# First score maxima of the 64-dimension attention moved into the end of the rope attention

## The chip, the cores and the metric

The kernel runs on the 8 cores of one Trainium2 chip. Each core computes 2 of the 16 batches by itself, and the program is the same on all. The metric is the device time of one execution in microseconds, that of the slowest core. Engines are named TensorE (PE in the rows), VectorE (DVE), ScalarE (ACT), GpSimd (POOL) and SyncE (SP, which issues transfers).

## The reference, cut to what matters

Two decoder layers on x (16 x 256 x 128) with a context of 1601 rows. Each step is a residual with a layer norm behind it:

```
x = _layernorm(x + _L0_attn_ref(...))       # rope attention, 16 heads of 8
x = _layernorm(x + _L0_xattn_ref(x, ctx))   # 16 heads of 64 over 1601 keys: "wide"
x = _layernorm(x + _L0_ffn_ref(...))
x = _layernorm(x + _L1_attn_ref(...))       # "chunked", 16 heads of 8
x = _layernorm(x + _L1_xattn_ref(x, ctx))   # "cross", 16 heads of 8 over 1601 keys
x = _layernorm(x + _L1_ffn_ref(...))        # switch of 8 experts

q = (x @ Wq).reshape(B, N, HEADS, DIM_HEAD).transpose(0, 2, 1, 3)        # in _L0_xattn_ref
sim = jnp.einsum('bhid,bhjd->bhij', q, k) * scale
attn = jax.nn.softmax(sim, axis=-1)
out = jnp.einsum('bhij,bhjd->bhid', attn, v)
```

The softmax is computed with each query's own maximum over the 1601 keys, which has to be known before the exponentials.

## The kernel before, in words

The stages rope, wide, chunked, cross and experts each stand in an `nc.Block()`. Within a block every engine has its own instruction list, ordered by semaphores. At a block's end all engines meet before any goes on.

The wide stage goes through the heads in pairs, 8 pairs a batch (index p, or G over both batches). A pair has two passes over the keys. In the first, TensorE makes scores with queries on the partitions: 16 chunks a pair (2 heads, 2 query tiles, 4 parts of 400 or 401 keys), alternating between two PSUM banks, and VectorE takes the maximum of each chunk (`scores` and `maxima`; L1470 and L1700). From the 16 part maxima VectorE makes two fp16 columns of MX, high and low part of minus the maximum (L1704, L1707, L1710). TensorE transposes MX (`max_rows`, L1478), and VectorE copies the rows into the other half of Q2 (`add_max`, L1718). In the second pass TensorE makes transposed scores, with K1 and Q1 (high halves) and with K2 and Q2 (the low parts and the rows of the maximum): `scoresT`, L1491 and L1492. ScalarE takes their exponentials (L1612), and TensorE weighs the values (L1504). Before a pair's transposed scores SyncE copies its high key halves from K1 into K2 (`copy_high`, L1446). The maxima of later pairs run beside the second pass of earlier ones; only those of the first pair stand alone.

Work of the next stage is put beside the stage before it. Keys and values of wide are made beside the rope attention. The units of its end (`post`) are a list, and each engine goes through it in that order, each doing its own part of a unit:

- `("beside", (-1, ("X",)))`: x of batch 0 turned for the wide stage (L390, L404).
- `("beside", (-1, ("Q", p)))`, p = 0, 1, 2: the first three pairs' queries. TensorE multiplies (L395), ScalarE writes the high half into Q1 (L409), VectorE writes the low half into Q2 (L435) and the high half's copy into Q1 (L436), two instructions of each, and frees the bank.
- `("FG", 0)`: last four heads of rope divided by their sums (L1065, L1228, L1231). `("EO",)`: the output turned (L1071, ScalarE L1157). `("EW",)`: output product (L1078), on VectorE bias, residual and statistics (L1239 to L147), on GpSimd the root (L1187). `("EN",)`: normalisation of x (L1249).

Units that use a shared PSUM bank get one of three in turn (`plan.add`); a unit has to wait until the last user of its bank has freed it. At the end of chunked, the order is written out by hand, and there the first maxima of cross already stand in it: kinds `"first"` (a chunk) and `"turn"` (the rows of the maximum), passed as `Following`. The ends of wide and chunked are such, that of rope is not.

Of the kernel before, what the change touches and what calls it, by code (L numbers as in the profile page):

```python
# [22 lines left out]
QT = S // 128  # L23
# [858 lines left out]
def attention8(k, kind, w, made, rows, beside=None, also=None, prologue_made=False, first_made=False, following=None):  # L882
# [23 lines left out]
    NO_BANK = ("EL", "EN", "A", "first", "turn_x")  # L906
# [32 lines left out]
    def bank_uses(b, us):  # L939

        return [(beside.phase, *u[1]) if u[0] == "beside" else (u[1], -1, u[2]) if u[0] == "turn" else (kind, b, u) for u in us
                if u[0] not in NO_BANK and not (u[0] == "beside" and u[1][1][0] in "WZ")]

# [12 lines left out]
    plan.add(bank_uses(NB, post), (0, 1) if following else banks)  # L956
# [5 lines left out]
    with ExitStack() as c:  # L962
# [33 lines left out]
        with nc.Block() as block:  # L996
            @block.sync
            def _(sp):
# [23 lines left out]
                if beside and beside.last:  # L1022
                    made.wait_made(sp)
                    beside.made.load(sp)
                    sp.wait_ge(t_full, NG * STEPS)
                    for g in range(beside.made.groups):
                        beside.made.spread(sp, 0, g)
                if also:
                    for n in range(NG, 2 * NG):
                        also.sync(sp, n)  # L1030

            @block.tensor
            def _(pe):
# [48 lines left out]
                def unit(b, par, u, g):  # L1082
                    if u[0] == "beside":
# [52 lines left out]
            def _(act):  # L1136
# [15 lines left out]
                def unit(b, u):  # L1152
                    if u[0] == "beside":
                        beside.act(act, *u[1])
                    elif u[0] == "EO":
                        take(act, b, u)
                        nc.scalar.activation(OT[:], M(b, u)[:, 0:S], ACT.Copy).then_inc(freed(b, u), 1)  # L1157
                    elif u[0] not in ("A", "MT", "FG", "EW", "EL", "EN", "first", "turn", "turn_x"):
                        made.act(act, b, u)
# [63 lines left out]
            def _(dve):  # L1223
# [46 lines left out]
                def body(b, par):  # L1270
                    for g in range(NG):
                        for u in units(b, g, True):
# [6 lines left out]
                            elif u[0] in ("FG", "EW", "EL", "EN"):  # L1279
                                end(b, b - 1, (g - 1) % 4, u)  # L1280
                            elif u[0] == "turn_x":
                                also.split_x(dve)
                            elif u[0] != "EO":
                                made.dve(dve, b, u)

                over_batches(body)
                for u in post:
                    if u[0] == "beside":
# [9 lines left out]
def wide_attention(k, w, made, later, later_rows):  # L1298
# [13 lines left out]
    cuts = [NK * c // 4 for c in range(5)]  # L1312
    CA = HB * QT * 4
    AB = len(SCORE_BANKS)
    back = [AB if i >= AB else CA - max(j for j in range(CA) if j % AB == i) + i for i in range(CA)]
# [41 lines left out]
    plan.add(bank_uses(-1, [("MT", 7)]), banks)  # L1357
# [5 lines left out]

    def chunk_of(ch):

        return ch // (QT * 4), ch // 4 % QT, ch % 4
# [28 lines left out]
    with ExitStack() as cx:  # L1395
# [17 lines left out]
        MX = sb("MX", [128, QT, 128], F16)  # L1413
        mpart = sb("mpart", [128, QT, HB, 4])
        mfull = sb("mfull", [128, QT, HB])
# [10 lines left out]
        s_full, s_free = sem("scores_full"), sem("scores_maxed")  # L1426
        t_full, e_done, pv_done = sem("scoresT_full"), sem("exp_done"), sem("pv_done")
        p_summed, d_summed = sem("exps_summed"), sem("exps_summed_by_vector")
        mx_ready, ot_ready = sem("max_ready"), sem("oT_ready")
        k2_ready = [sem(f"k2_ready{i}") for i in range(2)]  # L1430
        x1_ready, x2_ready, ve_ready, rstd_ready = sem("x1_ready"), sem("x2_ready"), sem("var_ready"), sem("rstd_ready")

        with nc.Block() as block:
            @block.sync
            def _(sp):
                def copy_high(G):

                    b, p = G // NP, G % NP
                    sp.wait_ge(made.hi_ready, b * 32 + p * 4 + 4)
                    if G < 2:  # L1440
                        sp.wait_ge(k2_set, G + 1)
                    if due((G - 1) * KT):
                        sp.wait_ge(t_full, (G - 1) * KT)
                    for i in range(HB):
                        r = slice(i * DQ, (i + 1) * DQ)
                        sp.dma_start(K2[r, p % 2, i, :], K1[r, p % 4, i, :]).then_inc(k2_ready[p % 2], 16)  # L1446

                for G in range(2):
                    copy_high(G)
# [3 lines left out]
                for G in range(2, NB * NP):  # L1453
                    copy_high(G)
# [4 lines left out]
            def _(pe):  # L1459
                def scores(G, p, ch, at, bt):  # L1460

                    n = G * CA + ch
                    if ch == 0:
                        after(pe, at, ("Q", p))
                        after(pe, -1 if bt == 0 and p < 4 else at, ("K", p, 3, bt))
                    if due(n + 1 - back[ch]):
                        pe.wait_ge(s_free, n + 1 - back[ch])
                    i, t, part = chunk_of(ch)
                    a, z = cuts[part], cuts[part + 1]
                    nc.tensor.matmul(k.ps[:, SCORE_BANKS[ch % AB], 0:z - a], Q1[:, p % 4, i, t * 128:t * 128 + 128], K1[:, p % 4, i, a:z],  # L1470
                                     start=True, stop=True, skip_group_check=True).then_inc(s_full, 1)

                def max_rows(b, G, u):

                    pe.wait_ge(mx_ready, G + 1)
                    begin(pe, b, u)
                    for t in range(QT):
                        last = nc.tensor.transpose(M(b, u)[:, t * 64:t * 64 + 64].bitcast(F16), MX[:, t, :], ident16[:])  # L1478
                    last.then_inc(filled(b, u), 1)

                def scoresT(b, G, p, t):
                    n = G * KT + t
                    if t == 0:
                        after(pe, b if p else b - 1, ("MT", (p - 1) % 8))
                        pe.wait_ge(k2_ready[p % 2], (G // 2 + 1) * 32)
# [73 lines left out]
                def unit(b, p, u):  # L1559
# [4 lines left out]
                    elif u[0] == "A":  # L1564
                        q = p + u[1]
                        scores(b * 8 + q, q % 8, u[2], -1 if b == 0 and q < 3 else b if p else b - 1, b if q < 8 else b + 1)
                    elif u[0] == "MT":
                        max_rows(b, b * 8 + p + 1, u)
# [123 lines left out]
            def _(dve):  # L1692
                def maxima(G, ch):
                    n = G * CA + ch
                    if ch == 0:
                        if due(G):
                            dve.wait_ge(mx_ready, G)
                    dve.wait_ge(s_full, n + 1)
                    i, t, part = chunk_of(ch)
                    nc.vector.tensor_reduce(mpart[:, t, 1 - i, part:part + 1], k.ps[:, SCORE_BANKS[ch % AB], 0:cuts[part + 1] - cuts[part]],  # L1700
                                            AX.X, ALU.max).then_inc(s_free, 1)
                    if ch == CA - 1:
                        dve.drain()
                        nc.vector.tensor_reduce(mfull[:], mpart[:], AX.X, ALU.max)  # L1704
                        cols = MX[:].rearrange("p t (i s) -> p t i s", s=DQ)
                        dve.drain()
                        nc.vector.scalar_tensor_tensor(out=cols[:, :, :, 0], in0=mfull[:], scalar=-1.0,  # L1707
                                                       in1=k.zero[:].unsqueeze(2).to_broadcast([128, QT, HB]), op0=ALU.mult, op1=ALU.add)
                        dve.drain()
                        nc.vector.scalar_tensor_tensor(out=cols[:, :, :, 1], in0=mfull[:], scalar=-1.0, in1=cols[:, :, :, 0],  # L1710
                                                       op0=ALU.mult, op1=ALU.subtract).then_inc(mx_ready, 1)

                def add_max(b, p, u):

                    take(dve, b, u)
                    for i in range(HB):
                        o = slice((1 - i) * DQ, (2 - i) * DQ)
                        nc.vector.tensor_copy(Q2[o, p % 4, i, :], M(b, u)[o, 0:S // 2].bitcast(F16))  # L1718
                    dve.drain().then_inc(freed(b, u), 1)  # L1719

# [50 lines left out]
                def unit(b, p, u):  # L1771
                    if u[0] == "beside":
                        later.dve(dve, -1, u[1])
                    elif u[0] == "A":
                        maxima(b * 8 + p + u[1], u[2])
                    elif u[0] == "MT":
                        add_max(b, (p + 1) % 8, u)
# [381 lines left out]
def decoder(nc, ins, out):  # L2159
    with ExitStack() as c:  # L2160
# [9 lines left out]
        with ExitStack() as cw:  # L2170
# [10 lines left out]
            made[NEXT_CONTEXT_AT:NEXT_CONTEXT_AT] = [(0, u) for u in turned + [("Z",)]]  # L2181
            with ExitStack() as cr:
                operands8 = attention8_operands(k, cr, "rope", of("rope"))
                attention8(k, "rope", of("rope"), operands8, attention8_rows(k, cr, "rope", operands8), beside=Beside(
                    "wide", made, operands, early=20, last=[(-1, ("X",))] + [(-1, ("Q", p)) for p in range(3)],
                    before_act=load_context, before_pool=operands.set_queries, after_sync=context.load_next))
            wide_attention(k, wide, operands, chunked, chunked_rows)
# [155 lines left out]
```

## Time and profile before

The median of 3 runs is 862.04 us (861.26 to 863.37). The profiled execution:

| | |
|---|---|
| its device time | 864.03 us |
| span of the slowest core (core 6) | 862.2 us |
| spans of all cores | 852.7 to 862.2 us |
| TensorE busy | 736.4 us (85%) |
| VectorE busy | 640.6 us (74%) |
| ScalarE busy | 483.3 us (56%) |
| GpSimd busy | 412.7 us (48%) |
| mean granted TensorE clock, core 6 | 0.951 |

The device time holds the span and 1.83 us around it. Busy shares are means over the whole program. Times in rows are counted from the start of the core's span. A granted clock of 1.00 is TensorE's full 2.4 GHz, 0.50 is 1.2 GHz; a value between is a mean over a stretch that holds both.

### The profile page before, as it was taken

How to read it: one execution, taken by the hardware profiler on the slowest of the kernel's cores; microseconds unless marked ns; L12 is line 12 of the kernel's file. 1: busy time of each engine (PE TensorE's matmuls, PEld its weight loads, DVE VectorE, ACT ScalarE, POOL GpSimd, SP SyncE). 2: the span in 40 equal slices, each digit the busy share in tenths (PEclk: the TensorE clock that was granted, in tenths of full speed). 3: DMA queues.
4: the chain of work that ended last, by engine and by line, in shares of the span. 5: the costliest groups of instructions: out<-in, count | busy, mean ns of one | idle time of the engine just before them, and what ended most of it. 6: DMA issues, size and time to landing. Idle time of an engine off the chain costs nothing. (4 is left out here: it accounts for less than half of the span.)

```text
span 862.2 us, 16125 instructions; the slowest of 8 cores (852.7 to 862.2 us)
## 1 busy us (share of the span) xinstructions
PE 736.4 (85%) x5684; PEld 361.9 (42%) x5684; DVE 640.6 (74%) x1359; ACT 483.3 (56%) x910; POOL 412.7 (48%) x358
## 2 busy tenths in 40 slices
PE   1777875888888999999978996886799999999896
PEld 1433431344444555655545664442233333332443
DVE  2667867678888888788887777887887888881445
ACT  1235671345556666566654421663477777676785
POOL 4713350466666666576667682522432226300463
PEclk9979996899999999999999996998899999998899
DMA  6010104000000000000001001100010002000000
GB/s 183 10 41 7 32 1 113 1 20 20 20 20 20 21 20 21 20 20 21 20 2 29 12 15 39 26 2 13 2 33 29 29 29 72 28 2 1 1 1 13
DMA packets 20045, 21.69 MB, mean 25 GB/s; under 512 B 5076, under 2 KB 14038, under 8 KB 19966
## 3 DMA queue, kind: packets, MB, share of 16 engines
q1 hardware_dynamic: 18048, 18.81, 8.2%
q10 hardware_dynamic: 1918, 1.87, 0.8%
q8 instruction: 45, 0.74, 0.4%
q14 instruction: 34, 0.28, 0.1%
HBM read 12.27 MB, written 0.26 MB: 15 GB/s over the span
## 5 line engine op out<-in xcount | busy, mean ns | idle before, releaser
L1661 POOL TENSOR_TENSOR wide_acc<-wide_acc,exps 128x512 f32<-128x512 f32 (+1 forms) x164 | 209.8, 1279 | 88.3 <-ACT exps L1612 75.7
L1142 ACT ACTIVATE exps<-banks 128x512 f32<-128x512 f32 (+1 forms) x272 | 154.1, 597 | 91.0 <-PE banks L1041 89.1
L1612 ACT ACTIVATE exps<-banks 128x512 f32<-128x512 f32 (+1 forms) x208 | 122.2, 597 | 118.0 <-PE banks L1492 107.6
L1700 DVE TENSOR_REDUCE wide_mpart<-banks 128x1 f32<-128x400 f32 (+1 forms) x256 | 138.2, 571 | 47.5 <-PE banks L1470 35.9
L839 DVE TENSOR_REDUCE cross_mpart<-banks 128x1 f32<-128x400 f32 (+1 forms) x256 | 132.6, 568 | 28.3 <-PE banks L815 24.6
L1470 PE MATMUL banks<-keys,wide_Q 128*128 128x400 f16 (+1 forms) x256 | 84.9, 354 | 31.6 <-DVE wide_mpart L1700 23.1
L1504 PE MATMUL banks<-exps,values 128*64 128x256 f32 (+1 forms) x832 | 111.8, 393 | 0.0
L1491 PE MATMUL banks<-wide_Q,keys 128*128 128x256 f16 (+1 forms) x416 | 102.9, 275 | 0.7 <-DVEq L1719 0.7
L1492 PE MATMUL banks<-wide_Q,wide_whole 128*128 128x256 f16 (+1 forms) x416 | 102.6, 275 | 0.0
L329 ACT ACTIVATE keys<-banks 64x512 f16<-64x512 f32 (+1 forms) x128 | 64.0, 500 | 46.6 <-PE banks L301 45.4
L815 PE MATMUL banks<-keys,queries_apart 128*128 128x400 f16 (+1 forms) x256 | 79.7, 348 | 8.2 <-DVE cross_mpart L839 5.9
L1041 PE MATMUL banks<-queries_apart,keys 128*128 128x512 f16 (+1 forms) x208 | 79.8, 392 | 6.0 <-ACT exps L1142 2.3
L353 DVE TENSOR_TENSOR keys<-banks,keys 64x512 f16<-64x512 f32 (+1 forms) x128 | 73.4, 574 | 13.7 <-ACTq L330 9.8
L504 POOL TENSOR_TENSOR keys<-cross_raw,cross_hi 128x512 f16<-128x512 f32 (+1 forms) x32 | 30.2, 946 | 97.2 <-ACT cross_hi L497 97.0
L1054 PE MATMUL banks<-exps,values 128*32 128x256 f32 (+1 forms) x832 | 68.6, 403 | 0.0
L1504 PEld LDWEIGHTS banks<-exps,values 128*64 128x64 f32 (+1 forms) x832 | 51.5, 137 | 36.7 <-issue 18.7
L1470 PEld LDWEIGHTS banks<-keys,wide_Q 128*128 128x128 f16 x256 | 23.5, 98 | 85.7 <-DVE wide_mpart L1700 57.1
L310 PE MATMUL banks<-wide_wv_parts,contextT 128*128 128x512 f16 (+1 forms) x156 | 43.5, 390 | 9.8 <-DVEq L1234 3.3
L1491 PEld LDWEIGHTS banks<-wide_Q,keys 128*128 128x128 f16 (+1 forms) x416 | 41.4, 100 | 19.0 <-ACT exps L1612 3.5
L815 PEld LDWEIGHTS banks<-keys,queries_apart 128*128 128x128 f16 x256 | 22.8, 99 | 60.9 <-DVE cross_mpart L839 46.3
L1492 PEld LDWEIGHTS banks<-wide_Q,wide_whole 128*128 128x128 f16 (+1 forms) x416 | 41.5, 100 | 16.1 <-issue 0.5
L333 ACT ACTIVATE values<-banks 128x512 f32<-128x512 f32 (+1 forms) x52 | 30.9, 595 | 27.7 <-PE banks L310 27.4
(243 smaller groups left out, 1132.3 us busy)
## 6 DMA issues: line engine op xcount, KB each, us to landing
wide_whole<-keys SPq DMA_DIRECT2D x32, 200.1 KB, 3.1
moe_whole<-in_moe_w SPq DMA_DIRECT2D x16, 256.0 KB, 3.1
wide_whole<-in_ctx ACTq DMA_DIRECT2D x1, 768.0 KB
wide_whole<-in_ctx SPq DMA_DIRECT2D x1, 768.0 KB
wide_whole<-in_wide_wk ACTq DMA_DIRECT2D x1, 512.0 KB, 6.2
wide_whole<-in_wide_wv ACTq DMA_DIRECT2D x1, 512.0 KB, 7.6
queries_apart<-room SPq DMA_DIRECT2D x32, 16.0 KB, 1.8
room<-in_wide_wq SPq DMA_DIRECT2D x1, 512.0 KB, 3.3
```

The lines of the kernel that those rows point to most:

```text
L353: nc.vector.tensor_tensor(K1[o, u[1] % 4, i, a:z], M(b, u)[r, 0:z - a], K1[r, u[1] % 4, i, a:z], ALU.subtract)
L815: last = nc.tensor.matmul(out[:, 0:z - a], QZ[:, par, 4 * g + j, t * 128:t * 128 + 128], KO[:, par, g, a:z], start=True, stop=True, skip_g ...
L839: nc.vector.tensor_reduce(mpart[:, t, j, part:part + 1], k.ps[:, score_banks[ch % AB], 0:cuts[part + 1] - cuts[part]], AX.X, ALU.max).then ...
L1041: nc.tensor.matmul(psB[0:kn[kt], i], KO[:, par, g, kt * 128:kt * 128 + kn[kt]], QZ[:, par, 4 * g + 2 * i:4 * g + 2 * i + 2, :], start=True ...
L1142: nc.scalar.activation(P[0:kn[kt], (g * STEPS + s) % 8].rearrange("p j q -> p (j q)"), psB[0:kn[kt], s % 2], ACT.Exp, scale=SCALE).then_in ...
L1470: nc.tensor.matmul(k.ps[:, SCORE_BANKS[ch % AB], 0:z - a], Q1[:, p % 4, i, t * 128:t * 128 + 128], K1[:, p % 4, i, a:z], start=True, stop= ...
L1491: nc.tensor.matmul(out, K1[:, p % 4, i, ks], Q1[:, p % 4, i, :], start=True, stop=False, skip_group_check=True)
L1492: last = nc.tensor.matmul(out, K2[:, p % 2, i, ks], Q2[:, p % 4, i, :], start=False, stop=True, skip_group_check=True)
L1504: last = nc.tensor.matmul(psO[i * DQ:(i + 1) * DQ, 0:S], V[0:kn[t], t, (2 * p + i) * DQ:(2 * p + i + 1) * DQ], P[0:kn[t], (p * KT + t) % 8 ...
L1612: nc.scalar.activation(P[0:kn[t], (p * KT + t) % 8].rearrange("k i q -> k (i q)"), psB[0:kn[t], (p * KT + t) % 2], ACT.Exp, scale=SCALE).t ...
L1661: nc.gpsimd.tensor_tensor(out[0:kn[t]], out[0:kn[t]], exps_of(p, t)[0:kn[t]], ALU.add).then_inc(p_summed, 1)
L1700: nc.vector.tensor_reduce(mpart[:, t, 1 - i, part:part + 1], k.ps[:, SCORE_BANKS[ch % AB], 0:cuts[part + 1] - cuts[part]], AX.X, ALU.max). ...
```

## The change

The functions of the wide stage's first pass (`scores`, `max_rows`, `maxima`, `add_max`, `copy_high`) and their buffers and semaphores are moved out of `wide_attention` into a new function `wide_rows`, unchanged, and its result is passed to the rope attention as `Following`. The rope attention's end gets a hand-written order. A query unit in it is split into `"ahead"` (TensorE's and ScalarE's part) and `"behind"` (VectorE's part). The first pair's copies into K2 and those of the second are issued at the end of rope's SyncE list, and MX is set to zero at the kernel's start. The wide block no longer begins with the first pair's maxima.

```diff
-    NO_BANK = ("EL", "EN", "A", "first", "turn_x")
+    NO_BANK = ("EL", "EN", "A", "first", "turn_x", "behind")
...
-    plan.add(bank_uses(NB, post), (0, 1) if following else banks)
+    plan.add(bank_uses(NB, post), (0, 1) if following and following.rows.phase == "cross" else banks)
...
+                    if rope and following:
+                        following.rows.first_copies(sp)
...
                 def unit(b, par, u, g):
-                    if u[0] == "beside":
+                    if u[0] in ("beside", "ahead"):
...
+                    if following:
+                        following.rows.set_max(dve)
                     dve.drain()
...
                 for u in post:
-                    if u[0] == "beside":
+                    if u[0] in ("beside", "behind"):
                         beside.dve(dve, *u[1])
...
+    def set_max(dve):
+        nc.vector.memset(MX[:], 0.0)
+
+    def first_copies(sp):
+        for G in range(2):
+            copy_high(sp, G)
+
+    rows = Named()
+    rows.first_scores = lambda pe, ch: scores(pe, 0, 0, ch, -1, 0)
+    rows.first_max_rows = lambda pe: max_rows(pe, -1, 0, ("MT", 7))
+    rows.first_maxima = lambda dve, ch: maxima(dve, 0, ch)
+    rows.first_add_max = lambda dve: add_max(dve, -1, 0, ("MT", 7))
...
-                for G in range(2):
-                    copy_high(G)
                 for t, src in loads:
...
-                for ch in range(CA):
-                    scores(0, 0, ch, -1, 0)
-                max_rows(-1, 0, ("MT", 7))
...
-                nc.vector.memset(MX[:], 0.0)
                 nc.vector.memset(ones[:], 1.0)
                 dve.drain().then_inc(started, 1)
-                for ch in range(CA):
-                    maxima(0, ch)
-                add_max(-1, 0, ("MT", 7))
...
+            rows = wide_rows(k, cw, operands)
             with ExitStack() as cr:
...
+                x_turned, chunks = ("beside", (-1, ("X",))), [("first", ch) for ch in range(rows.CA)]
+                q, q_low = [("ahead", (-1, ("Q", p))) for p in range(3)], [("behind", (-1, ("Q", p))) for p in range(3)]
+                order = [x_turned, ("FG", 0), q[0], ("EO",), q_low[0], ("EW",), q[1]] + chunks[:2] + [("EN",)] + chunks[2:4]
+                order += [q_low[1], q[2]] + chunks[4:] + [q_low[2], ("turn", "wide", ("MT", 7))]
+                following = Following(rows, order)
```

VectorE at the end of rope and the start of wide, before. `wide_Q1` and `wide_Q2` hold the queries, four rows are one query part; `UNCONDITIONAL_BRANCH` is the block's end:

```order
L1239 TENSOR_TENSOR rope_y<-banks,rope_bo 128x256
L1241 TENSOR_TENSOR rope_y<-rope_y,x 128x256
L142 BN_STATS rope_stats<-rope_y 128x6 x2
L145 BN_AGGR rope_mv<-rope_stats 128x2 x2
L147 TENSOR_SCALAR rope_ve<-rope_mv 128x2
L435 TENSOR_TENSOR wide_Q2<-banks,wide_Q1 64x256
L436 COPY wide_Q1<-wide_Q1 64x256
L435 TENSOR_TENSOR wide_Q2<-banks,wide_Q1 64x256
L436 COPY wide_Q1<-wide_Q1 64x256
L1249 TENSOR_SCALAR x<-rope_y,rope_mv,rope_rstd 128x128 x2
L996 UNCONDITIONAL_BRANCH
L1691 UNCONDITIONAL_BRANCH
```

Behind it stand two memsets, the 16 maxima of the first pair, the three small operations on MX and the two copies into Q2. Ahead of it stand query parts 0 and 1. In the changed kernel the same stretch, from the last statistics operation (line numbers of that kernel):

```order
L147 TENSOR_SCALAR rope_ve<-rope_mv 128x2
L1354 TENSOR_REDUCE wide_mpart<-banks 128x1 x2
L1251 TENSOR_SCALAR x<-rope_y,rope_mv,rope_rstd 128x128 x2
L1354 TENSOR_REDUCE wide_mpart<-banks 128x1 x2
L435 TENSOR_TENSOR wide_Q2<-banks,wide_Q1 64x256
L436 COPY wide_Q1<-wide_Q1 64x256
L435 TENSOR_TENSOR wide_Q2<-banks,wide_Q1 64x256
L436 COPY wide_Q1<-wide_Q1 64x256
L1354 TENSOR_REDUCE wide_mpart<-banks 128x1 x12
L1358 TENSOR_REDUCE wide_mfull<-wide_mpart 128x4
L1361 SCALAR_TENSOR_TENSOR wide_MX<-wide_mfull,zero 128x4
L1364 SCALAR_TENSOR_TENSOR wide_MX<-wide_mfull,wide_MX 128x4
```

All 16 maxima now stand ahead of the block's end, two of them ahead of the normalisation, and query part 1 has moved behind the output row. Query part 2, the two copies into Q2 and the block's end follow.

TensorE at the same place, before, from rope's last transposes to the transposes of MX; `room` holds x turned and the query weights, `keys` and `wide_Q` make the scores:

```order
L1071 MATMUL banks<-identity,rope_O 128x128 x2
L395 MATMUL banks<-room 128x256
L1078 MATMUL banks<-rope_wo,rope_OT 128x128 x2
L395 MATMUL banks<-room 128x256
L996 UNCONDITIONAL_BRANCH
L1458 UNCONDITIONAL_BRANCH
L1470 MATMUL banks<-keys,wide_Q 128x400 x3
```

and in the changed kernel:

```order
L1073 MATMUL banks<-identity,rope_O 128x128 x2
L1080 MATMUL banks<-rope_wo,rope_OT 128x128 x2
L395 MATMUL banks<-room 128x256
L1336 MATMUL banks<-keys,wide_Q 128x400 x3
L1336 MATMUL banks<-keys,wide_Q 128x401
L395 MATMUL banks<-room 128x256
L1336 MATMUL banks<-keys,wide_Q 128x400 x3
```

The output product has moved ahead of the second query unit, four score chunks ahead of the third, and the block's end behind the scores and the transposes of MX. ScalarE's and GpSimd's lists are the same as before.

## Rows read from the trace of the kernel before

**Rows 1.** Table of cores: span and mean granted clock.
```profile
core 6: 862.2 us, clock 0.951
core 7: 852.7 us, clock 0.961
```

**Rows 2.** Timeline, core 6, VectorE, end of rope: start, us, instruction, [idle before].
```profile
132.35 0.42 DVE L435 TENSOR_TENSOR wide_Q<-banks,wide_Q 64x256 f16<-64x256 f32 x1 [1.00 <-ACTq L410]
...
133.87 0.42 DVE L435 TENSOR_TENSOR wide_Q<-banks,wide_Q 64x256 f16<-64x256 f32 x1 [0.19 <-issue]
...
135.38 0.42 DVE L1239 TENSOR_TENSOR rope_y<-banks,rope_bo 128x256 f32<-128x256 f32 x1 [0.19 <-issue]
...
137.42 0.42 DVE L435 TENSOR_TENSOR wide_Q<-banks,wide_Q 64x256 f16<-64x256 f32 x1
...
138.87 0.60 DVE L1249 TENSOR_SCALAR x<-rope_y,rope_mv,rope_rstd 128x128 f32<-128x128 f32 x2
139.94 0.17 DVE L1755 MEMSET wide_MX<- 128x128 uint32 x1 [0.47 <-PEq L996]
```

**Rows 3.** Timeline, core 6, VectorE, start of wide.
```profile
140.56 9.35 DVE L1700 TENSOR_REDUCE wide_mpart<-banks 128x1 f32<-128x400 f32 x16 [0.38 <-PE banks L1470]
...
150.51 0.18 DVE L1710 SCALAR_TENSOR_TENSOR wide_MX<-wide_mfull,wide_MX 128x4 f16<-128x4 f32 x1
151.18 0.59 DVE L1718 COPY wide_Q<-banks 64x256 f16<-64x256 f16 x2 [0.49 <-PE banks L1478]
```

**Rows 4.** Timeline, core 6, TensorE, the same stretch.
```profile
133.85 0.68 PE L1078 MATMUL banks<-rope_wo,rope_OT 128*128 128x128 f32 x4 [1.55 <-DVEq L437]
...
134.37 0.60 PE L395 MATMUL banks<-room 128*128 128x256 f32 x2
...
140.03 0.83 PE L1470 MATMUL banks<-keys,wide_Q 128*128 128x400 f16 x2 [5.06 <-PEq L996]
...
151.85 0.39 PE L1491 MATMUL banks<-wide_Q,keys 128*128 128x256 f16 x1 [0.71 <-DVEq L1719]
```

**Rows 5.** Timeline, core 6, ScalarE and GpSimd at the end of rope.
```profile
132.30 0.38 ACT L1157 ACTIVATE rope_OT<-banks 128x256 f32<-128x256 f32 x1
...
137.56 0.69 POOL L1187 TENSOR_TENSOR rope_rstd<-rope_ve,minus_half 128x2 f32<-128x2 f32 x1 [14.98 <-DVE rope_ve L147]
```

**Rows 6.** Busy time by stretches, core 6: stretch, us, engines (x), clock, DMA share, GB/s.
```profile
142.00:144.00 2.00, 1.63 (x4) 0.31 (x3) 1.86 (x4) 0.00 (x0) 0.00 (x0) 0.50 0.93 250
...
152.00:154.00 2.00, 2.00 (x10) 1.23 (x9) 0.68 (x2) 0.60 (x1) 0.00 (x0) 0.50 0.00 0
154.00:156.00 2.00, 1.67 (x8) 0.63 (x7) 1.48 (x4) 0.60 (x1) 0.79 (x1) 0.55 0.00 0
...
170.00:172.00 2.00, 2.00 (x9) 0.99 (x9) 0.89 (x2) 0.60 (x1) 0.08 (x1) 0.50 0.00 0
```

**Rows 7.** Timeline, core 6, maxima in the wide stage at full clock.
```profile
158.70 3.21 DVE L1700 TENSOR_REDUCE wide_mpart<-banks 128x1 f32<-128x401 f32 x6 [1.07 <-PE banks L1470]
```

**Rows 8.** Timeline, core 6, block's end between chunked and cross attention.
```profile
609.75 1.19 DVE L862 TENSOR_TENSOR queries_apart<-banks,queries_apart 32x256 f16<-32x256 f16 x4 [0.38 <-PE banks L828]
...
611.35 0.59 PE L1041 MATMUL banks<-queries_apart,keys 128*128 128x512 f16 x1 [1.64 <-PEq L996]
```

**Rows 9.** Timeline, core 6, SyncE's queue (K2 copies, last parameter load).
```profile
139.91 2.44 SPq L1446 DMA_DIRECT2D wide_whole<-keys  x4
...
148.02 0.33 SPq L592 DMA_DIRECT2D room<-in_chunked_wv  x1
...
178.08 1.11 SPq L1446 DMA_DIRECT2D wide_whole<-keys  x2
```

**Rows 10.** First L1491 of core 7 and of core 0, and a stretch of core 0.
```profile
147.64 0.39 PE L1491 MATMUL banks<-wide_Q,keys 128*128 128x256 f16 x1 [0.71 <-DVEq L1719]
...
153.24 0.39 PE L1491 MATMUL banks<-wide_Q,keys 128*128 128x256 f16 x1 [0.71 <-DVEq L1719]
...
158.00:160.00 2.00, 2.00 (x15) 1.04 (x13) 1.06 (x2) 1.20 (x2) 1.12 (x1) 0.86 0.03 8
```

More of the change, by code:

```diff
@@ L939, in bank_uses @@
     def bank_uses(b, us):
-        return [(beside.phase, *u[1]) if u[0] == "beside" else (u[1], -1, u[2]) if u[0] == "turn" else (kind, b, u) for u in us
+        return [(beside.phase, *u[1]) if u[0] in ("beside", "ahead") else (u[1], -1, u[2]) if u[0] == "turn" else (kind, b, u) for u in us
                 if u[0] not in NO_BANK and not (u[0] == "beside" and u[1][1][0] in "WZ")]
@@ L1152, in unit @@
                 def unit(b, u):
-                    if u[0] == "beside":
+                    if u[0] in ("beside", "ahead"):
                         beside.act(act, *u[1])
@@ L1295, in _, with wide_rows, chunk_of, scores @@
                         end(NB, NB - 1, 3, u)
[L1298 removed]
+def wide_rows(k, c, made):
+    nc, ident16 = k.nc, k.ident16
+    NK, DQ, NP, HB, KT = NKC, 64, 8, 2, CKT
+    cuts = [NK * i // 4 for i in range(5)]
+    CA = HB * QT * 4
+    AB = len(SCORE_BANKS)
+    back = [AB if i >= AB else CA - max(j for j in range(CA) if j % AB == i) + i for i in range(CA)]
+    M, filled, freed, begin, take, after = bank_access(k, "wide")
+    sb, sem = buffers_of(nc, c, "wide")
+    K1, K2, Q1, Q2, k2_set = made.K1, made.K2, made.Q1, made.Q2, made.k2_set
+    MX = sb("MX", [128, QT, 128], F16)
+    mpart = sb("mpart", [128, QT, HB, 4])
+    mfull = sb("mfull", [128, QT, HB])
+    s_full, s_free, mx_ready, t_full = sem("scores_full"), sem("scores_maxed"), sem("max_ready"), sem("scoresT_full")
+    k2_ready = [sem(f"k2_ready{i}") for i in range(2)]
+    def chunk_of(ch):
+        return ch // (QT * 4), ch // 4 % QT, ch % 4
+    def scores(pe, G, p, ch, at, bt):
+        n = G * CA + ch
+        if ch == 0:
+            after(pe, at, ("Q", p))
+            after(pe, -1 if bt == 0 and p < 4 else at, ("K", p, 3, bt))
+        if due(n + 1 - back[ch]):
+            pe.wait_ge(s_free, n + 1 - back[ch])
+        i, t, part = chunk_of(ch)
+        a, z = cuts[part], cuts[part + 1]
+        nc.tensor.matmul(k.ps[:, SCORE_BANKS[ch % AB], 0:z - a], Q1[:, p % 4, i, t * 128:t * 128 + 128], K1[:, p % 4, i, a:z],
+                         start=True, stop=True, skip_group_check=True).then_inc(s_full, 1)
+    def max_rows(pe, b, G, u):
+        pe.wait_ge(mx_ready, G + 1)
+        begin(pe, b, u)
+        for t in range(QT):
+            last = nc.tensor.transpose(M(b, u)[:, t * 64:t * 64 + 64].bitcast(F16), MX[:, t, :], ident16[:])
+        last.then_inc(filled(b, u), 1)
+    def maxima(dve, G, ch):
+        n = G * CA + ch
+        if ch == 0:
+            if due(G):
+                dve.wait_ge(mx_ready, G)
+        dve.wait_ge(s_full, n + 1)
+        i, t, part = chunk_of(ch)
+        nc.vector.tensor_reduce(mpart[:, t, 1 - i, part:part + 1], k.ps[:, SCORE_BANKS[ch % AB], 0:cuts[part + 1] - cuts[part]],
+                                AX.X, ALU.max).then_inc(s_free, 1)
+        if ch == CA - 1:
+            dve.drain()
+            nc.vector.tensor_reduce(mfull[:], mpart[:], AX.X, ALU.max)
+            cols = MX[:].rearrange("p t (i s) -> p t i s", s=DQ)
+            dve.drain()
+            nc.vector.scalar_tensor_tensor(out=cols[:, :, :, 0], in0=mfull[:], scalar=-1.0,
+                                           in1=k.zero[:].unsqueeze(2).to_broadcast([128, QT, HB]), op0=ALU.mult, op1=ALU.add)
+            dve.drain()
+            nc.vector.scalar_tensor_tensor(out=cols[:, :, :, 1], in0=mfull[:], scalar=-1.0, in1=cols[:, :, :, 0],
+                                           op0=ALU.mult, op1=ALU.subtract).then_inc(mx_ready, 1)
+    def add_max(dve, b, p, u):
+        take(dve, b, u)
+        for i in range(HB):
+            o = slice((1 - i) * DQ, (2 - i) * DQ)
+            nc.vector.tensor_copy(Q2[o, p % 4, i, :], M(b, u)[o, 0:S // 2].bitcast(F16))
+        dve.drain().then_inc(freed(b, u), 1)
+    def copy_high(sp, G):
+        b, p = G // NP, G % NP
+        sp.wait_ge(made.hi_ready, b * 32 + p * 4 + 4)
+        if G < 2:
+            sp.wait_ge(k2_set, G + 1)
+        if due((G - 1) * KT):
+            sp.wait_ge(t_full, (G - 1) * KT)
+        for i in range(HB):
+            r = slice(i * DQ, (i + 1) * DQ)
+            sp.dma_start(K2[r, p % 2, i, :], K1[r, p % 4, i, :]).then_inc(k2_ready[p % 2], 16)
+    def set_max(dve):
[8 more added lines that the diff above has]
+    rows.first_add_max = lambda dve: add_max(dve, -1, 0, ("MT", 7))
+    rows.scores, rows.max_rows, rows.maxima, rows.add_max = scores, max_rows, maxima, add_max
+    rows.copy_high, rows.first_copies, rows.set_max = copy_high, first_copies, set_max
+    rows.CA, rows.phase, rows.used, rows.t_full, rows.k2_ready = CA, "wide", 0, t_full, k2_ready
+    return rows
@@ L1307, in wide_attention @@
+def wide_attention(k, w, made, rows, later, later_rows):
     nc, ident, ident16, minus_half, plan = k.nc, k.ident, k.ident16, k.minus_half, k.plan
@@ L1311, in wide_attention @@
     SCALE = float(DQ) ** -0.5
[L1312 to L1315, printed above, removed]
+    CA = rows.CA
     VS = [[0, 4, 7, 10, 13], [0, 5, 9, 13]]
@@ L1459, in _ @@
             def _(pe):
[L1460 to L1479, printed above, removed]
                 def scoresT(b, G, p, t):
@@ L1692, in _ @@
             def _(dve):
[L1693 to L1719, printed above, removed]
                 def end(b, be, G, gp, u):
```

43 lines of the change are left out of this document (12 added, 31 removed).

## The prediction

> **What bounds the kernel now.** I began with the table of cores, then read the page's 40 slices for the place of the change, then that place instruction by instruction in the timeline, with the waits, and last the granted clock by stretches. The slowest core is core 6, 862.2 us at a granted clock of 0.951; core 7 ends at 852.7 us with 0.961 [rows 1]. The page's chain of waits names only the last few per cent of the span, so the bound at the change has to be read from the timeline. There the rope attention has weighed its last head, and one chain runs through VectorE up to the first transposed scores of the 64-dimension stage, at 151.85 us [rows 4]. The reader should see VectorE working nearly without a hole from 132.35 us on [rows 2, 3], and TensorE idle or waiting: 1.55 us before the output product (L1078) and 5.06 us before the first scores (L1470), which start only behind the block's end [rows 4]. ScalarE's exps cannot start before 151.85 us, so whatever VectorE saves here reaches the end, unless TensorE's clock takes it back.
>
> **The change, part by part.** I walk VectorE's chain with the durations of before, from 132.35 us, where it leaves its wait for ScalarE's first query half. Nothing ahead of that point moves.
>
> The chain of before takes 151.85 - 132.35 = 19.50 us. The new order has these terms.
> - Query part 0: start to start 133.87 - 132.35 = 1.52 us [rows 2].
> - Output row, residual and statistics: 137.42 - 135.38 = 2.04 us. Its product no longer waits for that query part's bank; it needs ScalarE's OT copy, which ends at 132.30 + 0.38 = 132.68 us [rows 5]. With 0.68 us for the product [rows 4] it is there near 133.5 us, ahead of VectorE's 133.87.
> - Maxima 0 and 1: six of them with full banks took 3.21 us, 0.535 each [rows 7]: 1.07 us. The scores follow the output product and Q1. Q1 waits for part 0's bank, near 133.8 us, and takes 0.60 us [rows 4], so the scores are there by about 135.3 us, while VectorE comes to them near 135.9 us. GpSimd's root (0.69 us, begun 0.14 us behind the next VectorE instruction before [rows 2, 5]) lies beside these two maxima, as it lay beside a query part.
> - Normalisation: 0.60 us, and 0.19 us to the next instruction, the handover that stands twice among the query parts: 0.79 us [rows 2].
> - Maxima 2 and 3: 1.07 us. Query part 1: 1.52 us. TensorE gets both score banks full ahead of them, and issues Q2 in between.
> - Maxima 4 to 15: before, 16 took 9.35 us, 0.584 each [rows 3]. Twelve are 7.01 us.
> - Maximum of the parts and the two rows of MX: from 140.56 + 9.35 = 149.91 to 150.51 + 0.18 = 150.69 us [rows 3]: 0.78 us.
> - Query part 2: 1.52 us. It covers the two transposes on TensorE; before, VectorE stood 0.49 us for them [rows 3].
> - The two copies into Q2: 0.59 us.
> - The block's end, which is now behind all this. At the next such place in the program (chunked to cross attention) the last VectorE operation ends at 609.75 + 1.19 = 610.94 us and TensorE starts at 611.35 us [rows 8]: 0.41 us. The upper bound is this place itself before: 138.87 + 0.60 = 139.47 us to SyncE's and VectorE's first instructions at 139.91 and 139.94 us, and TensorE's at 140.03 us, 0.56 us behind [rows 2, 4, 9]. Without a block's end it was 0.08 us (151.18 + 0.59 = 151.77 to 151.85).
>
> Sum: 1.52 + 2.04 + 1.07 + 0.79 + 1.07 + 1.52 + 7.01 + 0.78 + 1.52 + 0.59 + 0.41 = 18.32 us, 1.18 less than 19.50. I take 0.08 off for handovers at the new seams that no row shows and keep **1.1 us**. Seen from the other side: gone are the block's end with the memset and the wait for the first scores, 140.56 - 139.47 = 1.09 us, and the 0.49 us wait for the transposes; back come 0.33 us of block's end on the path and 0.19 us behind the normalisation.
>
> Bounds of the unknown terms. If the ten maxima behind numbers 4 and 5 also ran at 0.535, another 0.49 us would go: gain 1.6. If the first scores and the root both came some 0.3 us late, the gain would be 0.5 or 0.6.
>
> Edits that I cost at nothing. The memset of MX (0.17 us [rows 2]) moves to the kernel's start, ahead of VectorE's first real work, which by the code waits for ScalarE's halves of loaded weights; uncovered it would cost 0.17. The four copies of key halves into K2 are issued before the block's end, beside the rope end. The parameter loads behind them keep their place in SyncE's queue but move: eleven issues, of which the first came behind the four copies, at 139.91 + 2.44 = 142.35 us, and the last at 148.02 us [rows 9]. Begun near 151 us they are issued by about 157 us. Behind them waits only the copy for the third pair of heads, which before began at 178.08 us [rows 9], so some 20 us of cover are left. That copy waits for TensorE's first 13 transposed steps anyway.
>
> TensorE's clock is the one thing in this stretch that the sum does not settle. It is granted 0.50 (1.2 GHz) while the scores are made, though TensorE is busy 1.63 of 2 us, still 0.50 in the first full stretch of the wide stage, and rises within 154 to 156 us [rows 6]. The new order has the same spacing of scores from number 4 on, so I keep 0.50 there and the 0.584. The Trainium skill ("TensorE: Matmul & The Clock Gate", Part 1 on the HAM clock gate) says that half rate is the default and recent activity releases it, with a transition that shifts with the phase of the monitor. By that page the removal of a 5 us hole could keep the full rate; the spacing rows speak against it. It is rival A below.
>
> **Against the measured time.** The profiled execution took 864.03 us, 1.83 us outside its span of 862.2. Less 1.1 us it is 862.93. It lies 1.99 us above the median of the runs, 862.04, so the median of after is 862.04 - 1.1 = **860.9 us**. Cores of other phases start the wide stage between 147.64 and 153.24 us [rows 10] by the same chain, so all gain alike.
>
> **The rivals.**
> A, the clock stays up. TensorE no longer rests 5.06 us. Then ten maxima save 0.49 us, and the stretch from 151.85 us to the rise near 155.8 us, with TensorE busy all of 2.00 us in 152 to 154 [rows 6], would save up to half of its 4 us, 2.0. Time 860.9 - 2.5 = 858.4 us. Against it: the spaced scores never raised the clock in ten microseconds, and at full rate each would fill less of its slot.
>
> B, the gain is given back by phase. The rise comes 4.0 us behind the wide stage's start on core 6, but on core 0 not before 158.5 us, 5.3 us behind 153.24 [rows 10]. A start 1.1 us earlier that still waits for the same later rise loses 0.5 us per microsecond, and the low stretch at 170 us [rows 6], where TensorE is also busy all the time, can grow likewise. With some 2 us more of low clock the gain is gone: 862.0 us.
>
> C, slower. The mechanism is the same clock, the place the wide stage's first pairs of heads and what follows in phase with them. The price is read off two cores: from the first L1491 to the end core 6 takes 862.2 - 151.85 = 710.35 us, core 7 852.7 - 147.64 = 705.06 us; low time is 2 x 0.049 x 862.2 = 84.5 us against 2 x 0.039 x 852.7 = 66.5 us. So 18.0 us of low clock go with 5.3 us, 0.29 us each [rows 1, 4, 10]. From 1.1 / 0.29 = 3.8 us of added low time the change is slower; 14 us, not much less than what separates two cores today, make 862.04 - 1.1 + 4.1 = 865.0 us. For it: such differences exist between cores that run the same program. Against: the slowest of eight is taken before and after, so the scatter is in both.
>
> D, the cover fails: the transposes are not hidden and the first scores come late. Then 0.49 + 0.3 us are lost, 861.7 us. This lies in the forecast's own range.
>
> **How the numbers follow.** Forecast with D: 0.66, own range 860.3 to 861.8 us. A 0.12, B 0.13, C 0.09. I take 0.3% (2.6 us) as what a measurement can tell from no change: faster is below 859.45, slower above 864.6. Faster gets A and a little of the forecast's tail, 0.14; slower gets a part of C, 0.05; the rest, 0.81, is no change. For the range I leave out the far half of A and of C: 859.2 to 863.2 us.
>
> **What would show it.** In the new trace, counted from VectorE's first query part: the output row at +1.5 us instead of +3.0; the normalisation at about +4.7; the third query part between the last row of MX and the two copies, which then start with no wait for TensorE; twelve maxima at 0.58 us each; the first L1550 (old L1491) at about +18.4 us instead of +19.50, some 0.4 us behind the last copy; the copies into K2 issued before that. Wrong would be: a VectorE wait at the first two maxima or ahead of the normalisation, a start of the wide stage at +19 or later, a clock of 1.00 in the scores (A), or a start at +18.4 with more low clock between 150 and 200 us (B, C).

## The result, and the profile after

The changed kernel takes 860.34 us (median of 21 runs), the kernel before in the same comparison 862.38 us (21 runs). The ratio is 0.9976 with a 95% interval of 0.9967 to 0.9985, so it is faster by 0.24%, some 2.1 us (1.3 to 2.8). A few executions of either kernel were disturbed as a whole (up to 923 us); every ratio, and the counts of runs in the last table of the experiments, leave them out. A second comparison later, with 5 runs, gave 0.9962 (0.9949 to 0.9975). The forecast was 860.9 us with a range of 859.2 to 863.2 us.

The profiled execution took 859.06 us, with a span of 857.3 us on its slowest core, core 0. The table of cores after (span, mean granted clock), two of its rows, for [rows 1]:

```profile
core 0: 857.3 us, clock 0.956
...
core 4: 851.4 us, clock 0.961
```

VectorE of core 0 at the seam after, from the timeline (start, us, instruction, idle before). They answer [rows 2] and [rows 3]:

```profile
130.62 0.42 DVE L435 TENSOR_TENSOR wide_Q<-banks,wide_Q 64x256 f16<-64x256 f32 x1 [0.96 <-ACTq L410]
...
132.13 0.42 DVE L1241 TENSOR_TENSOR rope_y<-banks,rope_bo 128x256 f32<-128x256 f32 x1 [0.19 <-issue]
...
134.14 1.05 DVE L1354 TENSOR_REDUCE wide_mpart<-banks 128x1 f32<-128x400 f32 x2
135.11 0.59 DVE L1251 TENSOR_SCALAR x<-rope_y,rope_mv,rope_rstd 128x128 f32<-128x128 f32 x2
135.82 1.06 DVE L1354 TENSOR_REDUCE wide_mpart<-banks 128x1 f32<-128x400 f32 x2
136.79 0.41 DVE L435 TENSOR_TENSOR wide_Q<-banks,wide_Q 64x256 f16<-64x256 f32 x1
...
138.22 6.98 DVE L1354 TENSOR_REDUCE wide_mpart<-banks 128x1 f32<-128x400 f32 x12
...
145.81 0.18 DVE L1364 SCALAR_TENSOR_TENSOR wide_MX<-wide_mfull,wide_MX 128x4 f16<-128x4 f32 x1
145.92 0.42 DVE L435 TENSOR_TENSOR wide_Q<-banks,wide_Q 64x256 f16<-64x256 f32 x1
...
147.37 0.59 DVE L1372 COPY wide_Q<-banks 64x256 f16<-64x256 f16 x2
```

The reader should see that no instruction between the first and the last waits for another engine. Even the last copies, which need TensorE's transposes, start straight behind the third query part. TensorE of the same core, for [rows 4]:

```profile
131.00 0.71 PE L1080 MATMUL banks<-rope_wo,rope_OT 128*128 128x128 f32 x4 [0.82 <-ACT rope_OT L1159]
...
132.56 0.50 PE L1336 MATMUL banks<-keys,wide_Q 128*128 128x400 f16 x2
...
146.05 0.40 PE L1344 MATMUL banks<-identity,wide_MX 128*128 128x128 f16 x2 [1.46 <-DVE wide_MX L1364]
...
148.52 0.37 PE L1550 MATMUL banks<-wide_Q,keys 128*128 128x256 f16 x1 [2.07 <-PEq L996]
```

From VectorE's first query part to the first transposed scores it is 148.52 - 130.62 = 17.90 us, in place of 19.50. I call this stretch the seam. On all eight cores it is 19.50 to 19.53 us before and 17.89 to 17.91 us after: **the seam gives 1.60 us** (1.60 to 1.62 core by core). What stands behind it, from the first transposed scores to the end of the span, is another matter. In the two profiled executions its median over the cores is 706.1 us before and 706.4 us after, but single cores spread from 705.1 to 710.4 us before and from 703.4 to 708.8 us after.

### The profile page after: what moved, and what is told of

Same layout as the page of the kernel before. It is cut to its first block and busy times, and to the rows that moved or that the text cites. A ratio compares the mean times of both kernels' runs of the same rounds, so it can differ in the third digit from the quotient of the medians.

```text
span 857.3 us, 16124 instructions; the slowest of 8 cores (851.4 to 857.3 us)
## 1 busy us (share of the span) xinstructions
PE 732.2 (85%) x5684; PEld 358.9 (42%) x5684; DVE 640.5 (75%) x1359; ACT 483.5 (56%) x910; POOL 413.0 (48%) x358
## 5 line engine op out<-in xcount | busy, mean ns | idle before, releaser
L353 DVE TENSOR_TENSOR keys<-banks,keys 64x512 f16<-64x512 f32 (+1 forms) x128 | 73.5, 574 | 13.6 <-ACTq L330 9.7
```

The source lines that it names most:

```text
L353: nc.vector.tensor_tensor(K1[o, u[1] % 4, i, a:z], M(b, u)[r, 0:z - a], K1[r, u[1] % 4, i, a:z], ALU.subtract)
```

## The experiments

### The change again

The same kernel, run beside the others.

> The changed kernel once more, beside the others. Theory (the gain is the shorter chain at the seam, 19.50 to 17.90 us, and passes on unchanged): 1.6 us below the kernel before, ratio 0.998. Rival (something later gives a further 0.5 us or more): 2.1 us below or more in every repetition, ratio 0.9975 or less, and the time from the first transposed scores of the wide stage to the end shorter on most cores than the 706.2 us (median of cores) of the kernel before.

Measured: 858.97 us (5 runs) against 862.35 us, ratio 0.9962 (0.9949 to 0.9975). The seam in its profile is 17.89 to 17.90 us on every core. The total is 3.3 us better (2.2 to 4.4), which is more than the seam gives; in the first comparison, 2.1 us (1.3 to 2.8), the seam's 1.6 us still lies within the interval. But the part behind the seam of the profiled execution does not show this further gain; its median is 707.8 us, longer than before. One execution is too little for that part: over the five runs the median core's span is 854.1 us, in the profiled one 856.2. Neither theory comes out as it was written: the ratio speaks for the rival, the profiled rest against it.

### Four PSUM banks for the first pair's chunks

```diff
+    FIRST_BANKS = SCORE_BANKS + TURNED_BANKS
+    def bank_of(G, ch):
+        return FIRST_BANKS[ch % 4] if G == 0 else SCORE_BANKS[ch % AB]
...
-        if due(n + 1 - back[ch]):
-            pe.wait_ge(s_free, n + 1 - back[ch])
+        apart = back[ch] if G else 4
+        if due(n + 1 - apart):
+            pe.wait_ge(s_free, n + 1 - apart)
```

> The changed kernel, with the first pair's 16 score chunks going through four PSUM banks (the two score banks and the two of the transposed scores, which stand idle there) in place of two. Theory (maxima 4 to 15 go at 0.582 us because a bank has to be freed and filled again within two maxima, at a low TensorE clock): with four banks they go at 0.49 us, twelve take 5.9 us in place of 6.98, and the kernel is 1.1 us faster than the changed one, near 859.2 us. Rival (VectorE's reduction itself takes 0.57 us there): twelve take 6.9 us as before and nothing is gained.

VectorE of core 6 and TensorE's first transposed scores with four banks, from the timeline:

```profile
132.03 0.42 DVE L435 TENSOR_TENSOR wide_Q<-banks,wide_Q 64x256 f16<-64x256 f32 x1 [0.95 <-ACTq L410]
...
139.64 5.87 DVE L1360 TENSOR_REDUCE wide_mpart<-banks 128x1 f32<-128x400 f32 x12
...
148.81 0.37 PE L1556 MATMUL banks<-wide_Q,keys 128*128 128x256 f16 x1 [2.08 <-PEq L996]
```

Twelve maxima take 5.87 us in place of 6.98, as the first theory said, and the seam is 148.81 - 132.03 = 16.78 us, 1.12 less, on every core. The total does not follow: 861.04 us (11 runs), ratio to the kernel before 0.9982 (0.9964 to 1.0001), where the changed kernel had 0.9976 and 0.9962. The local theory holds; its forecast of the total, 859.2 us, lies at the very edge of that interval, and no gain over the changed kernel shows. In the profile the part behind the seam is 709.9 to 710.7 us on seven cores and 707.3 us on core 7. The last part of the cross attention and what follows, by stretches, first core 6, then core 7 (stretch, us, busy of the engines, clock, DMA share, GB/s):

```profile
760.00:780.00 20.00, 18.23 (x151) 5.62 (x143) 13.13 (x32) 13.71 (x27) 0.00 (x0) 0.94 0.01 2
780.00:800.00 20.00, 18.50 (x148) 6.16 (x140) 3.50 (x15) 15.45 (x31) 0.02 (x1) 0.89 0.00 1
800.00:820.00 20.00, 17.51 (x77) 8.44 (x78) 7.14 (x17) 14.82 (x33) 12.51 (x13) 0.83 0.00 0
...
760.00:780.00 20.00, 18.16 (x152) 5.78 (x150) 11.74 (x29) 14.08 (x28) 0.00 (x0) 1.00 0.01 1
780.00:800.00 20.00, 16.21 (x130) 6.69 (x130) 5.72 (x20) 15.60 (x33) 2.62 (x4) 0.97 0.00 1
800.00:820.00 20.00, 19.88 (x93) 9.09 (x92) 7.56 (x15) 17.34 (x34) 13.32 (x12) 0.95 0.00 0
```

Same program, same instructions in both. Core 6 has a clock of 0.94, 0.89 and 0.83 where core 7 has 1.00, 0.97 and 0.95. In these 60 us that is 2 x 20 x (0.06 + 0.11 + 0.17) = 13.6 us at 1.2 GHz against 2 x 20 x (0.00 + 0.03 + 0.05) = 3.2. Core 6 needs 3.2 us more behind the seam. The same 60 us of all cores show what the version lost against the changed kernel. With four banks the mean clock from 760 to 820 us is 0.89 on cores 0 to 6 and 0.97 on core 7. In the changed kernel it is 0.89 on core 0 alone and 0.97 on the seven others; before, 0.89 on core 6, 0.94 on cores 0 and 4, and 0.97 on the others. For one of the seven, here is core 4 of the changed kernel:

```profile
760.00:780.00 20.00, 18.16 (x152) 5.69 (x148) 9.73 (x26) 14.51 (x28) 0.00 (x0) 1.00 0.00 1
780.00:800.00 20.00, 16.26 (x123) 7.79 (x123) 6.28 (x23) 15.67 (x36) 4.44 (x7) 0.91 0.01 1
800.00:820.00 20.00, 19.83 (x91) 8.20 (x90) 9.69 (x15) 17.32 (x32) 10.98 (x11) 1.00 0.00 1
```

In both profiles the core with 0.89 there, core 6 before and core 0 after, is the slowest of the eight. A clock of 0.89 in place of 0.97 over 60 us is 9.6 us of low time, and at the forecast's 0.29 us for one it costs 2.8 us; the medians behind the seam differ by 3.9 us (710.3 against 706.4). In the profiled executions, then, the 1.12 us and more were lost hundreds of microseconds behind the place where they were made. Why more cores meet this low stretch with four banks is not shown.

### Four banks and a TensorE that does not rest

```diff
+    def busy(n):
+        for _ in range(n):
+            nc.tensor.matmul(k.ps[:, WEIGHED_BANK, 0:400], Q1[:, 0, 0, 0:128], K1[:, 0, 0, 0:400], ...)
+    AFTER = {0: 0, 1: 1, 2: 1, 3: 4, 7: 6, 15: 4}
+    def first_scores(pe, ch):
+        scores(pe, 0, 0, ch, -1, 0)
+        busy(AFTER.get(ch, 1))
+    def first_max_rows(pe):
+        max_rows(pe, -1, 0, ("MT", 7))
+        busy(5)
```

> As the one with four banks, and TensorE also makes extra products into the bank of the weighed values, which nobody reads (one behind most chunks, four to six in the waits, five behind the transposes of the maxima). Theory of the clock (rival A of the prediction: a TensorE that does not rest keeps 2.4 GHz): granted clock 1.00 from 134 us to the wide stage's start, and the stretch of 3.9 to 5 us at 1.2 GHz behind that start is gone; up to 2 us faster than four banks alone, near 857.3 us. Rival (it falls all the same): clock 0.50 from about 134 us, each chunk with its extra product takes 0.66 us of TensorE, more than VectorE's 0.49, and it is 1 to 2 us slower than four banks alone, 860 to 861 us.

Busy time of core 0 by stretches:

```profile
136.00:140.00 4.00, 2.93 (x14) 0.94 (x13) 3.73 (x11) 0.76 (x2) 0.35 (x1) 1.00 0.00 0
140.00:144.00 4.00, 3.81 (x17) 1.09 (x18) 4.00 (x10) 0.00 (x0) 0.00 (x0) 1.00 0.00 0
144.00:148.00 4.00, 1.71 (x11) 0.63 (x9) 3.58 (x12) 0.00 (x0) 0.00 (x0) 1.00 0.00 0
148.00:152.00 4.00, 2.93 (x13) 1.49 (x14) 2.02 (x6) 1.20 (x2) 0.24 (x1) 0.64 0.60 175
```

The extra products held 2.4 GHz through the whole seam. Then the clock fell all the same, just behind the wide stage's start, as the timeline of the same core shows: the transposed-score products take 0.27 us each up to 148.95, and 0.42 by 149.89.

```profile
148.74 0.27 PE L1570 MATMUL banks<-wide_Q,keys 128*128 128x256 f16 x1 [1.34 <-PEq L996]
...
148.95 0.27 PE L1570 MATMUL banks<-wide_Q,keys 128*128 128x256 f16 x1
...
149.89 0.42 PE L1570 MATMUL banks<-wide_Q,keys 128*128 128x256 f16 x1
```

TensorE had been busy 1.71 of 4 us in 144 to 148 us, with rests ahead of the transposes (1.68 us) and at the block's end (1.34 us) that the extra products did not cover. These rests alone do not decide it: core 5 had the same ones (1.68 and 1.33 us), and its clock stayed at 1.00. The seam is 16.78 us as with four banks alone, since at four banks VectorE's pace does not depend on the clock: twelve maxima again took 5.87 us. The kernel takes 859.35 us (11 runs), ratio 0.9973 (0.9964 to 0.9981). So the theory's first half is shown, and its second half (the low stretch behind the start gone, 857.3 us) missed on seven of eight cores. On core 5 it came true: clock 1.00 in the first 30 us behind the start, and 705.6 us behind the seam against 707.2 to 710.1 on the others. The rival (0.50 all through, slower than four banks alone) fell. Whether the version beats the changed kernel, or the one with four banks alone, is not shown; the intervals of the ratios overlap.

### Nothing over the transposes

```diff
-                order += [q_low[1], q[2]] + chunks[4:] + [q_low[2], ("turn", "wide", ("MT", 7))]
+                order += [q_low[1], q[2]] + chunks[4:14] + [q_low[2]] + chunks[14:] + [("turn", "wide", ("MT", 7))]
```

> The changed kernel with VectorE's part of the third query unit moved from behind the last maximum to two maxima ahead of it, so that nothing covers TensorE's transposes of the maxima. Theory: VectorE then waits 0.45 to 0.5 us for them ahead of its two copies, and the chain at the seam is 18.4 us in place of 17.90; the kernel 0.5 us slower than the changed one, near 860.8 us. Rival (the wait is hidden by something else): chain 17.9 us.

VectorE of core 0, from the timeline:

```profile
148.69 0.18 DVE L1364 SCALAR_TENSOR_TENSOR wide_MX<-wide_mfull,wide_MX 128x4 f16<-128x4 f32 x1
149.36 0.59 DVE L1372 COPY wide_Q<-banks 64x256 f16<-64x256 f16 x2 [0.49 <-PE banks L1344]
```

The wait is back, 0.49 us as in [rows 3], and the seam is 18.35 to 18.38 us, 0.46 longer. The third query part's new place is worth that much, and the theory of the seam holds. The total, 860.09 us (12 runs), ratio 0.9976 (0.9961 to 0.9991), is near the 860.8 us expected, but it cannot be told from either comparison of the changed kernel. It does not prove the 0.5 us.

### What the runs say together about the part behind the seam

A profile is one execution. Each run, though, lists span and granted clock of all eight cores. With the median span of a core over the runs of a kernel, and twice (1 - mean clock) times the span as the time at 1.2 GHz, a balance can be made. The low time within the seam comes from the profiled execution and is good to some 0.5 us. All differences are against the before of the second comparison (27 runs).

| kernel (runs) | median core span, us | mean clock | low time | of it in the seam | gain of the span | seam alone |
|---|---|---|---|---|---|---|
| before (27) | 857.1 | 0.9571 | 73.5 | 16.0 | | |
| changed, first comparison (17) | 854.4 | 0.9600 | 68.4 | 14.7 | 2.7 | 1.6 |
| changed again (5) | 854.1 | 0.9607 | 67.1 | 14.7 | 3.0 | 1.6 |
| four banks (9) | 855.5 | 0.9588 | 70.5 | 10.0 | 1.6 | 2.7 |
| four banks, busy (11) | 854.5 | 0.9674 | 55.7 | 0.0 | 2.6 | 2.7 |
| rows uncovered (10) | 855.1 | 0.9594 | 69.4 | 14.9 | 2.0 | 1.2 |

Take the low time outside the seam: 57.5 us before, 53.7 and 52.4 in the changed kernel, 60.5 with four banks, 55.7 with the extra products, 54.5 with the rows uncovered. At the forecast's price of 0.29 us for one, the differences are worth +1.1, +1.5, -0.9, +0.5 and +0.9 us. Added to the seam they give 2.7, 3.1, 1.8, 3.2 and 2.1 us, against 2.7, 3.0, 1.6, 2.6 and 2.0 us measured. The balance closes within 0.2 us but for the busy kernel (0.6). The gains of the span are not sharp: when whole runs are drawn again at random, 95% of the draws give 2.0 to 3.4 us for the changed kernel and 1.4 to 4.3 for its repetition, so only the first is clear of the seam's 1.6, and there the runs of before belong to the other comparison.

The price itself can be checked in the profiles. For each of the 8 cores of the six profiled kernels I took the low time behind the seam (35 to 58 us) and the time behind the seam (703.4 to 710.7 us). A straight line through these 48 points rises by 0.29 us for each us of low time, with a correlation of 0.93, and 40 of the points lie within 1 us of it. So the part behind the seam follows the low clock, whichever of the six kernels it is.

This is an account, not a controlled experiment: no run changed the phase alone. A kernel with four banks and a delay that restores the old start, and a ladder of delays at the seam, would have told it apart; they were not run. Nor was the move of the K2 copies undone by itself.

## Why the prediction was right, and where it was not

**The chain at the seam** was the right one: VectorE from the first query part to the block's end. Its steps went as forecast. Here are its terms, forecast against the timeline of core 0 (starts in the fences above):

| term | forecast | measured |
|---|---|---|
| query part 0 | 1.52 | 1.51 |
| output row | 2.04 | 2.01 |
| maxima 0, 1 | 1.07 | 0.97 |
| normalisation | 0.79 | 0.71 |
| maxima 2, 3 | 1.07 | 0.97 |
| query part 1 | 1.52 | 1.43 |
| maxima 4 to 15 and MX | 7.79 | 7.70 |
| query part 2 | 1.52 | 1.45 |
| copies into Q2 | 0.59 | 0.59 |
| block's end | 0.41 | 0.56 |
| sum | 18.32 | 17.90 |

**The step that was mis-sized is the sum's handovers.** The gain at the seam is 1.60 us where I kept 1.1. Starts follow each other sooner than the start-to-start times of before made it: the next instruction's start overlaps the end of the one before where nothing is drained between them (the second query part of core 0 starts at 136.79, though the pair of maxima is shown until 135.82 + 1.06 = 136.88). The two pairs of maxima alone, 0.97 us each in place of 1.07, make 0.20 us. In all it is 0.57 us over eight terms, and the 0.08 us I took off for new handovers pointed the wrong way. Against it, the block's end cost 0.56 us (148.52 - 147.96), not 0.41. I chose the analogous place of [rows 8] over this very place, whose 0.56 us I had called the upper bound and which was the right row.

**The covers** held. The first scores were ready ahead of VectorE, GpSimd's root lay beside the maxima, the transposes beside query part 2. The twelve maxima went at 0.582 us, forecast 0.584. All cores gained alike at the seam. SyncE's K2 copies came still earlier than I said, as its queue after shows, and no engine waited for a transfer between 130 and 200 us, though the parameter loads now start behind the block's end:

```profile
111.35 7.02 SPq L1385 DMA_DIRECT2D wide_whole<-keys  x4
148.32 0.34 SPq L1531 DMA_DIRECT2D wide_wo<-in_wide_wo  x1
```

I had put them beside the rope attention's end; in the code the wait ahead of them is for the steps of its first batch only.

**The clock, rival A**, was excluded rightly for the changed kernel: 0.50 through the spaced scores. Core 0 after, by stretches:

```profile
140.00:142.00 2.00, 1.78 (x4) 0.42 (x4) 1.75 (x4) 0.00 (x0) 0.00 (x0) 0.50 0.00 0
...
148.00:150.00 2.00, 1.48 (x7) 0.88 (x8) 0.14 (x2) 0.43 (x1) 0.00 (x0) 0.50 0.32 47
```

The busy kernel then showed that the clock could be held: 1.00 through the whole seam on every core. The Trainium skill ("TensorE: Matmul & The Clock Gate", Part 1 on the HAM clock gate) says that half rate is the default and activity releases it. In the scores the traces agree: 1.00 with the extra products, 0.50 without.

**Where the argument about the rest was one-sided.** Rivals B and C let the part behind the seam only take away. By the balance it gave 1.1 us more for the median core in the first comparison; by the device times, 2.1 us less 1.6, it is 0.5. One place where it can give is visible in the profile: the second low stretch of the wide stage, which all eight cores had before ([rows 6] for core 6), is missing on cores 4 and 5 after. First core 0, which has it, then core 4:

```profile
164.00:166.00 2.00, 0.59 (x5) 0.29 (x3) 1.84 (x6) 0.60 (x1) 1.26 (x2) 1.00 0.00 0
166.00:168.00 2.00, 1.60 (x9) 0.80 (x11) 2.00 (x5) 0.10 (x1) 0.57 (x1) 0.95 0.00 0
168.00:170.00 2.00, 2.00 (x9) 0.69 (x8) 0.04 (x1) 0.50 (x1) 1.26 (x1) 0.50 0.00 0
...
164.00:166.00 2.00, 0.94 (x4) 0.38 (x5) 1.90 (x4) 0.00 (x0) 1.22 (x1) 1.00 0.00 0
166.00:168.00 2.00, 2.00 (x18) 1.09 (x17) 0.85 (x3) 0.60 (x1) 0.76 (x1) 1.00 0.00 0
168.00:170.00 2.00, 1.86 (x16) 0.98 (x15) 1.96 (x5) 0.81 (x2) 1.26 (x2) 1.00 0.00 0
```

TensorE of both rests beside the next maxima, at 164 to 166 us. On core 0 the clock then falls just as the dense work begins, and in 168 to 170 us TensorE needs all of its time for 9 products, where core 4 makes 16 in 1.86 us. The end of the first pair of heads (ScalarE's copy of the output, L1675) then lies at

```profile
178.99 0.38 ACT L1675 ACTIVATE wide_oT<-banks 128x256 f32<-128x256 f32 x1 [0.30 <-PE banks L1563]
...
176.47 0.38 ACT L1675 ACTIVATE wide_oT<-banks 128x256 f32<-128x256 f32 x1 [0.31 <-PE banks L1563]
```

178.99 - 148.52 = 30.47 us behind the start of the stage on core 0, and 176.47 - 147.98 = 28.49 us on core 4: this stretch, with the longer low stretch at the start, costs core 0 2.0 us. Core 4 is done 703.4 us behind the seam, core 5 in 704.5, most others in about 706.4, and core 0, which also has the low stretch from 760 us on, in 708.8. The rests do not settle it here either: core 5 was busy 0.52 of 2 us in 164 to 166 us and kept 1.00, core 3 was busy the same 0.52 and fell to 0.50 in 168 to 170 us. The median of the eight, 706.4 us, is not below the 706.1 of before, so this profile does not show the further gain itself.

**The price of rival C** was counted over two different stretches. Of the 18.0 us of low clock between cores 6 and 7, 5.9 us lie ahead of the first L1491, while the 5.3 us of time are counted behind it. Of the pair alone, 12.1 us behind the seam would give 0.44 us each. That 0.29 is nevertheless what all 48 cores give is luck.

**The number.** The total of 860.3 us came out near the 860.9 forecast, but the gain did not come out near 1.1 us: it is 2.1. Of it 1.6 us come from the seam, shown on every core. The other 0.5 us (1.7 in the second comparison) are put down to less low clock behind the seam; that is argued from the balance, and the first comparison alone does not tell them from nothing. Part of the miss is hidden by luck: the forecast started from a median of before of 862.04 us (3 runs), and with 21 runs it is 862.38, so both errors partly cancel in the time. The 0.3% that I took as the least a measurement can tell was also too wide; with 21 runs a side, 0.24% was told from none. What decides on which cores the low stretches fall stays open.

## What to carry to other kernels

A change at a stage's seam can be read to a tenth of a microsecond from one core's chain, if starts are laid against starts and the block's end is priced from the row of the same place. Whether it reaches the total is another question in a kernel whose TensorE changes its clock many times: compare the low-clock time outside the changed stretch as well, over all cores and runs. An engine that waits for a reduced set of buffers (here two PSUM banks at 0.58 us a chunk, against 0.49 with four) is worth the look, but judge it by many runs, since the 1.1 us it gave at the seam were not in the total.

## What the hardware showed that I had not expected

- With four banks a maximum costs VectorE 0.49 us (5.87 / 12), at 1.2 GHz in the four-bank kernel and at 2.4 GHz in the busy one, though a single one is listed with 0.57 us; successive reductions overlap. With two banks it is 0.58 us at 1.2 GHz: the loop of freeing and filling a bank sets the pace.
- On core 0 of the busy kernel the clock held 1.00 in a stretch in which TensorE was busy 1.71 of 4 us, and fell within the next 2 us, in which the dense work began. On core 5, busy 1.79 of the same 4 us, it did not fall. So where such a fall comes, it can come late and hit the dense work behind a rest, and the same program meets it on one core and not on the next.
- A microsecond at 1.2 GHz behind the seam goes with 0.29 us of time in this kernel (48 cores of six profiles), not with half a microsecond, and at the seam itself the clock cost nothing once four banks were in use (16.78 us with some 10 us of low clock in it, and with none).
- With four banks, seven of eight cores agreed in the part behind the seam within 0.8 us (709.9 to 710.7), although their stages start up to 3.2 us apart. In the kernel before, the eight spread over 5.3 us.
